# VectorE's order, a transpose and four SBUF-to-SBUF transfers for the block inverses, and substitution by rows

### What does this kernel compute?

```python
# x: (16, 64, 256); NK = 16 key heads, NV = 32 value heads, 128 wide
q, k, v, z = split(x_normed @ W_qkvz.T);  b, a = split(x_normed @ W_ba.T)
q, k, v = silu(depthwise_conv4(q, k, v))
beta = sigmoid(b);  g = -exp(A_log) * softplus(a + dt_bias)
q, k = l2norm(q), l2norm(k)          # each key head serves two value heads
for t in range(64):                  # for every batch element and value head
    state = state * exp(g[t])
    delta = beta[t] * (v[t] - k[t] @ state)
    state = state + outer(k[t], delta)
    o[t] = q[t] @ state
core = rms_norm(o) * (1 + norm_w) * silu(z)
x = x + core @ W_out.T
x = x + cross_attention(layernorm(x), ctx)
x = x + ffn(layernorm(x))            # weights reduced to -1, 0, 1
```

### What does the change do?

Substitution goes from the last column backwards, `a_row` and `x_col` in place of `a_col` and `x_row`, so that the result in `sub_x` has its rows across the tile's parts instead of its columns; the number of elements of every multiply and subtract is the same. The transpose that fills `sub_a` writes contiguously. A new function on VectorE, `gather_inverses`, transposes `sub_x` into `sub_t` (now also called `x_rows`), and four transfers go from there to the diagonal of `xinv`, without `scr_x`. On VectorE, the additions of units 2 and 3 of step n-2 move ahead of the transpose and `lower_blocks`, and `right_side` stands between the two halves of `p_blocks`. The semaphores follow.

```diff
@@ -116,6 +116,7 @@
         qk, rn, v, v_acc = (arena[:, k * 2 * TOK:(k + 1) * 2 * TOK].rearrange("p (c t) -> p c t", c=2) for k in range(4))
+        x_rows = sub_t
         x_in = attn
         xn = vt[:].rearrange("p a b c d -> p (a b c d)").rearrange("p (t d) -> p t d", d=D)
         w_ba = u1[:].rearrange("p a b c -> p (a b c)")[:, 0:KC * 2 * NV].rearrange("p (k c) -> p k c", k=KC)
...
@@ -323,15 +320,14 @@
                 if not last:
                     tail_loads()
-                sp.wait_ge(s_sub, at["sub"])
-                sp.dma_start(scr_x.rearrange("b a g c t -> (b a g) (c t)"),
-                             sub_x[:].rearrange("p c t -> p (c t)")).then_inc(s_xout, 16)
-                sp.wait_ge(s_xout, at["x_out"])
-                sp.wait_ge(s_xfree, at["x_out"])
+                sp.wait_ge(s_xt, at["next"])
+                if n.at_least(1):
+                    sp.wait_ge(s_xfree, at["step"])
+                else:
+                    sp.wait_ge(s_zero, 4)
                 for b in range(QB):
-                    for par in range(2):
-                        sp.dma_start(xinv[b * HALF + par:(b + 1) * HALF:2, :, b * HALF:(b + 1) * HALF],
-                                     scr_x[b, par].rearrange("g c t -> c g t")).then_inc(s_xin, 16)
+                    rows = slice(b * HALF, (b + 1) * HALF)
+                    sp.dma_start(xinv[rows, :, rows], x_rows[rows]).then_inc(s_xs, 16)
                 if last >= 1:
                     sp.dma_start(sub_x[:].rearrange("p c t -> p (c t)"), io["eye"]).then_inc(s_eye, 16)
                 else:
@@ -355,7 +351,7 @@
         @block.gpsimd
         def _(pool):
-            nc.gpsimd.memset(xinv[:], 0.0).then_inc(s_xfree, 16)
+            nc.gpsimd.memset(xinv[:], 0.0).then_inc(s_zero, 1)
             for tile in (a21[0], a21[1]):
                 nc.gpsimd.memset(tile[:], 0.0).then_inc(s_zero, 1)
             nc.gpsimd.memset(sqsum[:], 0.0).then_inc(s_zero, 1)
@@ -369,15 +365,17 @@
                 pool.wait_ge(s_eye, n.lin(16, 16))
                 pool.wait_ge(s_at, n.lin(1, 1))
-                for s in range(HAND if n.last() else HALF - 1):
-                    c, r = s // 2 + 1, HALF - 1 - s
-                    a_col = sub_a[:, s:s + 1, s + 1:].broadcast_to([P, c, r])
-                    x_row = sub_x[:, 0:c, s:s + 1].broadcast_to([P, c, r])
-                    if s:
-                        pool.wait_ge(s_sub, n.lin(SUBS, 2 * s))
-                    nc.gpsimd.tensor_tensor(sub_t[:, 0:c, 0:r], a_col, x_row, ALU.mult).then_inc(s_sub, 1)
-                    pool.wait_ge(s_sub, n.lin(SUBS, 2 * s + 1))
-                    nc.gpsimd.tensor_tensor(sub_x[:, 0:c, s + 1:], sub_x[:, 0:c, s + 1:], sub_t[:, 0:c, 0:r],
+                if n.at_least(1):
+                    pool.wait_ge(s_xs, n.lin(64))
+                for k in range(HAND if n.last() else HALF - 1):
+                    c, row = HALF - 1 - k, HALF // 2 - 1 - k // 2
+                    a_row = sub_a[:, c:c + 1, 0:c].broadcast_to([P, k // 2 + 1, c])
+                    x_col = sub_x[:, row:, c:c + 1].broadcast_to([P, k // 2 + 1, c])
+                    if k:
+                        pool.wait_ge(s_sub, n.lin(SUBS, 2 * k))
+                    nc.gpsimd.tensor_tensor(sub_t[:, row:, 0:c], a_row, x_col, ALU.mult).then_inc(s_sub, 1)
+                    pool.wait_ge(s_sub, n.lin(SUBS, 2 * k + 1))
+                    nc.gpsimd.tensor_tensor(sub_x[:, row:, 0:c], sub_x[:, row:, 0:c], sub_t[:, row:, 0:c],
                                             ALU.subtract).then_inc(s_sub, 1)
             def period(n, before=None, two=None):
...
@@ -744,16 +742,16 @@
                 dve.wait_ge(s_wt, 1)
                 nc.vector.tensor_scalar(wsum[:, 4:6], wsum[:, 2:4], -1.0, None, ALU.mult).then_inc(s_wt, 1)
-            def substitute(n, subs):
-
-                for s in subs:
-                    c, r = s // 2 + 1, HALF - 1 - s
-                    a_col = sub_a[:, s:s + 1, s + 1:].broadcast_to([P, c, r])
-                    x_row = sub_x[:, 0:c, s:s + 1].broadcast_to([P, c, r])
-                    dve.wait_ge(s_sub, n.lin(SUBS, 2 * s))
-                    nc.vector.tensor_tensor(sub_t[:, 0:c, 0:r], a_col, x_row, ALU.mult).then_inc(s_sub, 1)
-                    dve.wait_ge(s_sub, n.lin(SUBS, 2 * s + 1))
-                    nc.vector.tensor_tensor(sub_x[:, 0:c, s + 1:], sub_x[:, 0:c, s + 1:], sub_t[:, 0:c, 0:r],
+            def substitute(n, cols):
+
+                for k in cols:
+                    c, row = HALF - 1 - k, HALF // 2 - 1 - k // 2
+                    a_row = sub_a[:, c:c + 1, 0:c].broadcast_to([P, k // 2 + 1, c])
+                    x_col = sub_x[:, row:, c:c + 1].broadcast_to([P, k // 2 + 1, c])
+                    dve.wait_ge(s_sub, n.lin(SUBS, 2 * k))
+                    nc.vector.tensor_tensor(sub_t[:, row:, 0:c], a_row, x_col, ALU.mult).then_inc(s_sub, 1)
+                    dve.wait_ge(s_sub, n.lin(SUBS, 2 * k + 1))
+                    nc.vector.tensor_tensor(sub_x[:, row:, 0:c], sub_x[:, row:, 0:c], sub_t[:, row:, 0:c],
                                             ALU.subtract).then_inc(s_sub, 1)
             def final_substitution(n):
@@ -815,8 +813,14 @@
                 if n.at_least(1):
                     dve.wait_ge(s_sub, n.lin(SUBS))
                 rows = a_diag[:].rearrange("p h r q t -> p t (h r q)").unsqueeze(2)
-                nc.vector.transpose(sub_a[:].rearrange("p s t -> p t s"),
-                                    rows.broadcast_to([P, HALF, 2, PARTS])).then_inc(s_at, 1)
+                nc.vector.transpose(sub_a[:], rows.broadcast_to([P, HALF, 2, PARTS])).then_inc(s_at, 1)
+
+            def gather_inverses(n):
+
+                dve.wait_ge(s_sub, n.lin(SUBS, SUBS))
+                if n.at_least(1):
+                    dve.wait_ge(s_xs, n.lin(64))
+                nc.vector.transpose(x_rows[:].rearrange("s g (i a) -> s i a g", a=2), sub_x[:]).then_inc(s_xt, 1)
             def lower_blocks(n):
@@ -830,17 +834,16 @@
                         kq1v[rows, :, 1, HALF:].unsqueeze(1).broadcast_to([HALF, REP, QUADS, HALF]),
                         dec[rows, :, :, HALF:2 * HALF], ALU.mult).then_inc(s_a21, 1)
-            def p_blocks(n):
-
-                if n.at_least(2):
+            def p_blocks(n, r):
+
+                if not r and n.at_least(2):
                     dve.wait_ge(s_o, n.lin(4, -4))
-                for r in range(REP):
-                    dec = decay[:, n.lin(1), r]
-                    for c in range(2):
-                        nc.vector.scalar_tensor_tensor(p1[:, n.slot, r, :, c * SEQ:(c + 1) * SEQ], kq1v[:, :, 0], parity[c],
-                                                       dec[:, :, 0:2 * HALF], ALU.mult, ALU.mult).then_inc(s_p, 1)
-                        nc.vector.scalar_tensor_tensor(p2[:, n.slot, r, :, c * HALF:(c + 1) * HALF], kq2v[:, :, 0], parity[c],
-                                                       dec[:, :, 2 * HALF:], ALU.mult, ALU.mult).then_inc(s_p, 1)
+                dec = decay[:, n.lin(1), r]
+                for c in range(2):
+                    nc.vector.scalar_tensor_tensor(p1[:, n.slot, r, :, c * SEQ:(c + 1) * SEQ], kq1v[:, :, 0], parity[c],
+                                                   dec[:, :, 0:2 * HALF], ALU.mult, ALU.mult).then_inc(s_p, 1)
+                    nc.vector.scalar_tensor_tensor(p2[:, n.slot, r, :, c * HALF:(c + 1) * HALF], kq2v[:, :, 0], parity[c],
+                                                   dec[:, :, 2 * HALF:], ALU.mult, ALU.mult).then_inc(s_p, 1)
             def right_side(n):
                 norm = w_out[n.slot][:, WO:WO + REP]
@@ -880,21 +883,24 @@
                 convolve(n, 1)
                 if not n.at_least(1):
                     finish_decays(n)
-                    dve.wait_ge(s_zero, 3)
+                    dve.wait_ge(s_zero, 4)
                 convolve(n, 2)
                 if two is not None:
                     add_out(two, (0, 1))
                 inverse_rows(n)
+                if before is not None:
+                    gather_inverses(before)
                 convolve(n, 3)
                 normalize(n)
                 diagonal_blocks(n)
+                if two is not None:
+                    add_out(two, (2, 3))
                 spread_blocks(n)
                 lower_blocks(n)
-                if two is not None:
-                    add_out(two, (2, 3))
-                p_blocks(n)
+                p_blocks(n, 0)
                 if before is not None:
                     right_side(before)
+                p_blocks(n, 1)
                 split_z(n)
                 if not n.last():
                     convolve(n.next(), 0)
@@ -911,6 +917,7 @@
             convolve(Step(0), 0)
             schedule(dve, period)
             final_substitution(Step(NK - 1))
+            gather_inverses(Step(NK - 1))
             thresholds()
             right_side(Step(NK - 1))
             for r in range(REP):
@@ -1112,7 +1119,7 @@
```

(16 more changed lines are left out.)

### Where does the old version spend its time?

How to read it: one execution, slowest core, us unless ns; L and a number is a source line. 1 busy time by engine, 2 the same in 40 slices (tenths; PEclk the granted TensorE clock), 3 DMA queues, 4 the chain that set the end, 5 groups by cost and what they waited for, 6 DMA issues and landing times. The chain is left out here.

```text
span 824.4 us, 16998 instructions
## 1 busy us (share of the span) xinstructions
PE 725.2 (88%) x5330; PEld 586.2 (71%) x5330; DVE 654.0 (79%) x1236; ACT 507.0 (62%) x907; POOL 527.5 (64%) x1030
## 2 busy tenths in 40 slices
PE   5975899898989898989898989898989998772788
PEld 4544478777777777877787777777787877661368
DVE  4959859888888888888888888888888887348783
ACT  3676758484848485848585748575757575122661
POOL 3506768677777777777777786778686853693200
PEclk9999899999999999999999999999999999995979
DMA  3100020211112111202020202020302036100001
GB/s 104 56 0 27 18 74 23 70 28 65 41 49 56 34 42 47 65 25 68 22 56 33 57 33 79 11 65 25 85 5 65 2 86 235 33 0 0 2 0 52
DMA packets 54258, 37.80 MB, mean 46 GB/s; under 512 B 39120, under 2 KB 43472, under 8 KB 53840
## 3 DMA queue, kind: packets, MB, share of 16 engines
q1 hardware_dynamic: 54224, 37.38, 15.7%
HBM read 32.12 MB, written 5.24 MB: 45 GB/s over the span
## 5 line engine op out<-in xcount | busy, mean ns | idle before, releaser
L782 DVE SCALAR_TENSOR_TENSOR arena<-bank,w_tap,arena 128x504 f32<-128x504 f32 (+2 forms) x384 | 255.0, 727 | 28.1 <-ACT arena L497 25.3
L378 POOL TENSOR_TENSOR sub_t<-sub_a,sub_x 128x126 f32<-128x126 f32 (+22 forms) x476 | 176.1, 370 | 119.2 <-DVE sub_a L818 71.5
L380 POOL TENSOR_TENSOR sub_x<-sub_x,sub_t 128x126 f32<-128x126 f32 (+22 forms) x476 | 185.0, 389 | 37.3
L1030 PE MATMUL bank<-x_hi,w_split 128*128 128x512 f32 x512 | 189.9, 419 | 6.1 <-POOL w_split L366 3.8
L1030 PEld LDWEIGHTS bank<-x_hi,w_split 128*128 128x128 f32 x512 | 98.1, 192 | 41.1 <-DVE arena L782 14.3
L1179 PE MATMUL bank<-w_out,core 128*128 128x256 f32 x512 | 122.4, 388 | 3.1 <-DVE core L868 2.2
L497 ACT ACTIVATE arena<-bank,w_tap 128x512 f32<-128x512 f32 x128 | 85.9, 686 | 43.3 <-PE bank L1030 43.3
L1179 PEld LDWEIGHTS bank<-w_out,core 128*128 128x128 f32 x512 | 97.2, 193 | 19.2 <-DVE core L868 2.4
L1030 PE MATMUL bank<-x_lo,w_split 128*128 128x512 f32 x256 | 101.4, 396 | 0.0
L1030 PE MATMUL bank<-x_hi,wz_split 128*128 128x512 f32 x256 | 93.5, 417 | 7.5 <-DVE arena L782 6.8
L396 POOL TENSOR_TENSOR sqsum<-sqsum,osq 128x1024 f32<-128x1024 f32 x32 | 77.3, 2417 | 20.7 <-DVE sub_x L756 17.7
(11 more groups left out here) (153 smaller groups left out, 1424.1 us busy)
## 6 DMA issues: line engine op xcount, KB each, us to landing
w_raw<-in_w_qkv SPq DMA_DIRECT2D x16, 512.0 KB, 4.5
w_out<-in_w_out SPq DMA_DIRECT2D x16, 257.0 KB, 3.9
wz_raw<-in_w_z SPq DMA_DIRECT2D x16, 256.0 KB, 3.2
sub_x<-in_eye SPq DMA_DIRECT2D x16, 256.0 KB, 3.0
scr_x<-sub_x SPq DMA_DIRECT2D x16, 256.0 KB, 2.0
xinv<-scr_x SPq DMA_DIRECT2D x128, 32.0 KB, 2.2
arena<-in_w SPq DMA_DIRECT2D x2, 1024.0 KB, 5.0
attn<-in_x SPq DMA_DIRECT2D x2, 512.0 KB, 3.9
```

Of the source, the lines that this page charges most:

```text
L378: nc.gpsimd.tensor_tensor(sub_t[:, 0:c, 0:r], a_col, x_row, ALU.mult).then_inc(s_sub, 1)
L380: nc.gpsimd.tensor_tensor(sub_x[:, 0:c, s + 1:], sub_x[:, 0:c, s + 1:], sub_t[:, 0:c, 0:r], ALU.subtract).then_inc(s_sub, 1)
L782: ins = nc.vector.scalar_tensor_tensor(out, pre, w_tap[n.slot][:, blk * TAPS + tap:blk * TAPS + tap + 1], out, ALU.mult, ALU.add)
L1030: ins = mm(out, split[:, a, col(kc)], x[:, kc, x_cols], start=(k == 0), stop=(k == len(terms) - 1))
```

### What were the times without the change?

| | |
|---|---|
| median of 3 runs | 826.43 us (826.17 to 827.6) |
| the profiled execution, its own time | 826.15 us |
| its span | 824.4 us |
| mean granted TensorE clock | 0.959 |
| TensorE matmul busy | 725.2 us (88%) |
| VectorE busy | 654.0 us (79%) |
| GpSimd busy | 527.5 us (64%) |
| ScalarE busy | 507.0 us (62%) |
| DMA packets under 512 B | 39120 of 54258 |

### What happened to the run time?

Run time went down by 1.4%.

The changed kernel takes 816.08 us (815.81 to 817.02) beside 827.01 us of the kernel before on the same chip: ratio 0.9858, 95% interval 0.9843 to 0.9874, so 11 to 12 us or 1.4% faster. The profiled execution spans 815.2 us.

The account below looks back on a forecast made before the run. The prediction took the loop of VectorE and GpSimd, 39.6 us a step, to bind the kernel: 826.4 less 13 (steady steps), 2 (contiguous transpose) and 2 (last solve's transfers) gives about 809 us, range 798 to 819.

Parts of the forecast that it names:

- the late additions: VectorE adding units 2 and 3 into attn: TensorE's wait ahead of the first solve product, 14 times, 33.6 us in all.
- a loop between VectorE and GpSimd: VectorE's gather must wait for GpSimd's last subtraction: 0.9 us a step gained where 2.4 were on offer, 13 us over 14.
- limit without the loop: Whole kernel if the loop does not bind: 826.4 - 33.6 - 2 = 791 us.
- The length of the loop: Steady step, transpose to next transpose: 30.5 + 6.7 + 1.3 + about 1.1 us, sum 39.6 us.
- I expect its speed unchanged: GpSimd's substitution by rows keeps its element counts, so transpose start to last subtraction stays 30.5 us.
- its way to a slower kernel: Row form costs GpSimd 40 ns more on each of 62 operations: loop 42.1 us, kernel about 846 us; slower 0.05.
- The rest of the loop: VectorE after the last subtraction: third convolution to next transpose 6.7 us, additions 1.3, gather about 1.1.
- its contiguous write: VectorE's transpose with contiguous output is somewhat quicker: 2 or 3 us more gained, if so.
- The period of before: Time between two transposes in the kernel before, taken as 40.5 us.
- The last step: Before the last solve TensorE waits 4.1 us for transfers; a gather and four transfers give back about 2 us.
- The sum: Whole kernel: 826.4 - 13 - 2 - 2 = about 809 us.

### Why was the prediction right in its outcome, and which terms were wrong?

The changed kernel took 816.1 us beside 827.0, 1.4% less, where 809 us were forecast. The cause of the gain is that two of VectorE's additions moved out of TensorE's way, worth 30 us alone; about 18 us of it are given back, because VectorE then has to wait for GpSimd in each step and GpSimd became slower.

- **That the late additions were TensorE's wait: right.** The forecast was that the 33.6 us ahead of the first solve product came from VectorE's two additions into `attn` standing behind the transpose and the lower blocks. With nothing but those additions moved ahead, the kernel took 797.8 us against 828.0, ratio 0.964. This is the main cause of the gain.
- **That most of it is given back, by a loop between VectorE and GpSimd: right.** The forecast was that the gather makes VectorE wait for GpSimd's last subtraction before the convolution, blocks and transpose that start GpSimd's next substitution. The trace after shows this chain without a gap, and VectorE waiting at the gather in 14 steps. With three rounds of substitution left out of each step, 2.0 us of GpSimd's time, the period fell by 1.9 us to 38.1 and the kernel took 790.4 us. The full change took 816.1, so the tie and the slower row form together cost about 18 us against the 797.8 of the order alone: 10 us the row form, as the kernel with the column form put back (806.1 us) shows, and about 8 us the rest. The forecast's limit without the loop was 791; the order alone stayed 7 us above it, as there the trip through DRAM came last, with 12.6 us of waiting on TensorE.
- **The length of the loop: 39.6 us forecast, 40.04 measured.** The step that failed is "I expect its speed unchanged". The substitution by rows has the same element counts, but takes longer on GpSimd: from transpose to last subtraction 31.5 us in the step shown (387.53 to 419.0) against the 30.5 taken from before (391.21 to 421.67), and on average of 13 steps 31.3 against 30.6. With the column form put back in the changed kernel this stretch was 30.7 us, the period 39.4 and the time 806.1 us; its inverses come out turned the wrong way round, so that it shows time alone. The forecast also named this as its way to a slower kernel, with 40 ns more on each of the 62 operations: about a dozen of the 31 subtractions took some 20 to 50 ns more, the multiplies nothing, 0.7 us a step in place of 2.5. The rest of the loop was sized at 9.1 us and took 8.7, with the gather at 1.11 us against 1.1. The transpose took 1.99 us in place of 2.11, but hardly for its contiguous write, for which the sum held 2 us: with the strided write it took 2.02 us in the changed kernel and 2.02 to 2.05 in that with the order alone, so the write is worth about 0.04 us a step.
- **The period of before: 40.5 us taken, 40.93 on average.** I read one pair of transposes. In about every third step TensorE's clock dropped to near half after the 2.4 us of idle time, and 16 products took 3.44 us in place of 2.02. After the change the idle time is at most 1.04 us, the drop doesn't come there, and this is worth (40.93 - 40.5) x 13 = 5.6 us. The two errors, 0.44 us too little for the loop and 0.43 too little for before, cancel: 0.89 us gained in a step where 0.9 was forecast. That is luck. The Trainium skill's "TensorE: Matmul & The Clock Gate", section "What's actually happening", has the throttled state as the default and activity as what lifts it. The traces agree as far as they go: the 16 products ran slow only behind idle time of 2.26 us and more, though not behind all of it, as they took 2.02 us after 3.02 us idle in the changed kernel with the additions late again.
- **The last step: 2 us forecast, nothing at the end.** Between the last transpose and the last solve's first product 38.06 us became 34.61. Of these 3.45 us, 1.1 lie ahead of the end of the substitution and aren't the transfers'. From there to the product 8.87 us became 6.52, about the 2 us forecast for a gather and four transfers in place of a store and eight loads, and TensorE's wait for them fell from 4.1 to 1.7 us. But what follows waits for GpSimd: it first does its weight thresholds, then the last sums of squares, and TensorE waits 5.4 us for those where it did not wait before. The last transpose came 9.6 us earlier than before, the end of the span 9.2 us.
- **The pipeline's start: not in the forecast, 1.95 us lost.** The third transpose came at 147.19 in place of 145.24. The first gather waits 6.7 us for the first substitution, but of this only 0.3 us is left ahead of the third gather. The rest is the gather itself and the additions, which now stand ahead of the transpose.
- **The sum:** 13 x 0.89 = 11.6 us gained in the steady steps, 1.95 lost ahead of them, and about 0.4 lost behind: 9.2 us between the two spans, where 17 were forecast. Between the medians it is 11 to 12, as the profiled execution was one of the fastest of the kernel before and the slowest of the changed one. In the steady steps three errors cancel: the substitution took 0.83 us a step more than was put into the loop (10.8 us in 13 steps), the rest of the loop 0.39 less (5.1), and the period of before was 0.43 longer (5.6). What is missing from the 17 us is mostly the 2 us for the write, the 2 us of the last step, the start, and that there are 13 such steps and not 14.

What stays open: how the rest of the row form's 0.68 us a step on GpSimd, beyond the 0.46 us of the operations themselves, comes about; why the strided transpose took 2.11 us in the kernel before and 2.02 in two others; and what decides that the clock drops after one stretch of idle time and not after an equal one. That only the gather's place costs, with another place for it on VectorE, was not tried, nor was `right_side` between the halves of `p_blocks` by itself.

### To carry to other kernels

When an engine waits with no releaser named, list every wait that the program puts ahead of the instruction and look for the one that ended just before it: here it was two additions on an engine that looked far from the path, and moving two lines was worth 3.6%. Before a step is moved from a DMA to an engine, ask what that engine must then wait for: here the store's wait for the inverses held up only what stood behind it in the DMA queue, while VectorE passed its wait at the gather on to the convolution, the blocks and the next transpose, and closed a loop with an engine that had 5 us to spare. And take a period over many steps, not from one pair, since a clock drop may come in only some of them.

### What did the runs show of the hardware?

- GpSimd's time for equal element counts differed with where the rows started. A 10 by 13 float32 subtraction in place took 0.43 us with columns, with its inner run beginning at the fourth element of a group of four, and 0.48 with rows, beginning at the first. Multiplies of the same size were equal, 0.42 to 0.43 us. The two forms also lie in different parts of the tile, and no run separates the two.
- A GpSimd operation beside VectorE's took nearly a microsecond longer. In the changed kernel the 8 by 17 multiply took 1.36 us, where it took 0.43 in the kernel before:

```profile
402.31 1.36 POOL L376 TENSOR_TENSOR sub_t<-sub_a,sub_x 128x136 f32<-128x136 f32 x1
...
402.36 0.67 DVE L727 TENSOR_TENSOR decay<-decay,beta_keep  x1
402.96 0.41 DVE L730 TENSOR_TENSOR decay<-decay,beta_keep  x1
403.41 0.81 DVE L735 TENSOR_TENSOR decay<-decay,consts 128x512 f32 x1
```

```profile
405.81 0.43 POOL L378 TENSOR_TENSOR sub_t<-sub_a,sub_x 128x136 f32<-128x136 f32 x1
```

  The three VectorE operations beside it read both inputs from SBUF. The Trainium skill's "SBUF — State Buffer", section "Who interferes with whom", says that a VectorE instruction with two SBUF inputs contends with a GpSimd instruction that reads SBUF. The trace agrees, with 1.36 us against 0.43. Beside the convolution, whose one input lies in PSUM, the same kernel's GpSimd operations kept their times: the 9 by 15 multiply at 405.67 took 0.43 us.
- TensorE's granted clock can fall in some steps and not in others after equal idle time: in the kernel before it was 0.53 after 2.35 us and 1.00 after 2.49 us. In the changed kernel with the additions late again the 16 products took 2.02 us after 3.02 us of idle time early on, and 3.37 us after 3.03 us later. After at most 1.52 us of idle time in the steady steps, with the order alone changed, they took 2.05 us.
